# Spectral graph layer with residual and layer norm on 8 cores: the own rows of column block 7 are turned on TensorE during block 3 instead of arriving already turned

## The chip, the cores and the metric

The kernel runs on all 8 NeuronCores of one Trainium2 chip. Each core computes 512 of the 4096 output rows and reads the whole of the matrix `adj` for it; the cores don't talk to each other. The metric is the device time in microseconds of the slowest core.

## The reference

```python
def _L0_gnn_ref(x, evals, evecs, t):          # x 4096x128, evecs = adj 4096x4096, float32
    t_eff = jnp.clip(t[0], 1e-08, None)
    x_spec = jnp.einsum('nk,nc->kc', evecs, x)
    coefs = jnp.exp(-evals * t_eff)[:, None]
    return jnp.einsum('nk,kc->nc', evecs, coefs * x_spec)
x = _layernorm(x + _L0_gnn_ref(x, L0_gnn_evals, adj, L0_gnn_t), axis=-1)
```

So there are two products with the same matrix. The first sums over all 4096 rows of `adj`. The second needs only the core's own 512 rows of `adj`, but with the column index on the partitions, which is the transpose ("turned") of how the rows are read for the first product.

## The kernel before, in words

**Tiling.** The columns of `adj` are cut into nine blocks (`WIDTHS`: 256, seven times 512, 256). Block 0 is the first, block 8 (`LAST`) the last. A block's 4096 rows come in loads of 1 MB (`LOAD` = 2048 columns of float32 on 128 partitions), 8 per wide block and 4 per narrow one, 64 in all. A load is worked on in two chunks of 128x1024. Column tiles of 128 are numbered `kt` 0 to 31; block 7 holds `kt` 26 to 29.

**First product.** Every number is split into a high and a low part, to keep float32's precision with faster matmuls. ScalarE (ACT) makes the high part of a chunk (`split_high`, L484), VectorE (DVE) the low part (`split_low`, L568), each into one of six places (`SPLIT`). TensorE (PE) then runs `first_products`: for a chunk of a wide block six matmuls of 512 columns, high times high (L664), high times low (L665), low times high (L668), all added in the block's bank of PSUM (named `y_ps` or `turn_ps`).

**Second product.** When a block is complete, ACT copies its sums (`copy_y`), PE turns them (`turn_y`, L715), DVE scales them by the exponentials (`scale_y`, L589), ACT and DVE split them (`spectrum_high` L514, `spectrum_low` L596), and for each `kt` PE runs three matmuls with the turned own rows (`second_product`, L722, L723, L726). The turned own rows of a `kt`, 128x512, are split by `evict_high` (L496) and `evict_low` (L573) from where they wait.

**Where turned own rows come from.** The load that holds a block's own rows is `own_load(b)`.
- Blocks 0 to 4 (`EARLY`): it is sent near the start; PE turns it with four 128x128 transposes per `kt` (`turn`, L698), into one of two banks, in turn.
- Blocks 6 and 5 (`MIDWAY`): it is sent before its time, within block 1 and block 2 (`WITHIN`). Its two chunks go through the first product there; PE turns one `kt` after each of the next four chunks; ACT and DVE in turn copy a turned tile to the buffer `aside` (`park`, L500 and L578).
- Blocks 7 and 8 (`GIVEN`): the own rows come a second time, already turned, from the input `adj_turned` (1 MB for block 7, 0.5 MB for block 8), by `load_turned` (L407), the last transfers that SyncE (SP) issues before the output.

`aside` has five places. Blocks 7 and 8 use those of blocks 2 and 3 again (`ASIDE_BEFORE`).

**Order.** Each engine runs a fixed list, written by `plan()` in counts of chunks; the work beside the splits on ACT and DVE lags by `lead(c)`, up to four chunks. SP sends the loads in the order of `RING` into eight places (`RAW`) of the buffer `raw`: a load waits until the load that was eight before it has been split (L427), and, if that was one whose own rows PE turns, until they are turned (L430).

Of the kernel before, what the change touches and what calls it, by code (L numbers as in the profile page):

```python
# [37 lines left out]
LAST = BLOCKS - 1  # L38
# [5 lines left out]
AHEAD = 4  # L44
# [8 lines left out]
FIRST_KT = [s // P for s in STARTS] + [KT]  # L53
# [6 lines left out]
def own_load(b):  # L60
    return FIRST_LOAD[b] + OWN_AT[b]
# [5 lines left out]


EARLY = [1, 2, 3, 4]
MIDWAY = [6, 5]  # L70
WITHIN = {6: 1, 5: 2}
PARKED = [2, 3, 4] + MIDWAY


GIVEN = [7, LAST]


ASIDE_OF = {2: 0, 3: 1, 4: 2, 6: 3, 5: 4, 7: 0, LAST: 1}
ASIDE_BEFORE = {7: 2, LAST: 3}
# [7 lines left out]

MIDWAY_AT = [FIRST_LOAD[WITHIN[_b]] + 3 for _b in MIDWAY]

# [7 lines left out]
RING += [("adj", load) for load in range(FIRST_LOAD[1], LOADS) if ("adj", load) not in RING]  # L97
for _b, _load in zip(MIDWAY, MIDWAY_AT):
    RING.remove(("adj", own_load(_b)))
# [13 lines left out]
CHUNKS = len(CHUNK_TABLE)  # L113
# [7 lines left out]
def block_of_kt(kt):  # L121
    return max(b for b in range(BLOCKS) if FIRST_KT[b] <= kt)

TURN_ORDER = [_kt for _b in [0] + EARLY + MIDWAY for _kt in range(FIRST_KT[_b], FIRST_KT[_b + 1])]
PARK_ORDER = [_kt for _kt in TURN_ORDER if block_of_kt(_kt) in PARKED]
# [52 lines left out]
def plan():  # L180

    beside = {name: {} for name in ("turn_first", "turn", "park", "evict", "copy_y", "turn_y", "scale", "high", "low", "second")}

    def add(name, c, what):
        beside[name].setdefault(c, []).append(what)

    for kt, (first, leave) in enumerate(zip(TURN_FIRST, LEAVE_AT)):
        add("turn_first", first, kt)
        add("park" if block_of_kt(kt) in PARKED else "evict", leave, kt)
    for b in range(BLOCKS):  # L190
        after, tiles = END[b], WIDTHS[b] // P
        own = CHUNKS_OF[own_load(b)][0]
        for j in range(tiles):
            kt = FIRST_KT[b] + j
            if b in MIDWAY:
                add("turn", own + 1 + j, kt)
                add("park", own - 1 + j, kt)
            if b in PARKED or b in GIVEN:
                at_end = CHUNKS - AHEAD + (kt - FIRST_KT[GIVEN[0]]) // 2
                add("evict", at_end if b in GIVEN else END[b - 1] + 13 + j, kt)  # L200
        if b == LAST:
            continue

        copy, turn, scale, second = (-1, 3, 1, 7) if b == 0 else (2, 3, 5, 8) if b == LAST - 1 else (0, 5, 4, 11)
        add("copy_y", after + copy, b)
        add("turn_y", after + turn, b)
        add("scale", after + scale, b)
        add("high", after + scale + 1, b)
        add("low", after + scale + 1, b)
        for j in range(tiles):  # L210
            if b < LAST - 1 or j < 1:
                add("second", after + second + j, FIRST_KT[b] + j)
    return beside


def heat_layernorm(nc, x, adj, adj_turned, evals, t, out):
    beside = plan()

    with ExitStack() as ctx:
# [6 lines left out]
        def sem(name):  # L226
            return ctx.enter_context(nc.semaphore(name))
# [41 lines left out]
        x_loaded = [sem(f"x_loaded{k}") for k in range(len(X_PIECES))]  # L269
        turned_loaded = [sem(f"turned_loaded{b}") for b in GIVEN]  # L270
        spectrum_loaded = sem("spectrum_loaded")
# [19 lines left out]
        at_lo_ready = sem("at_lo_ready")  # L291
# [40 lines left out]
        def set_aside(kt):  # L332
            b = block_of_kt(kt)
            j = kt - FIRST_KT[b]
            return aside[:, ASIDE_OF[b], j * OWN:(j + 1) * OWN]

        def turn_bank(kt):

            return yt_ps[:] if TURN_ORDER.index(kt) % 2 == 1 else turn_ps[:, 0]

        def turned_tile(kt):
            b = block_of_kt(kt)
            return set_aside(kt) if b in GIVEN or b in PARKED else turn_bank(kt)

        def parked_there(sequencer, kt):

            n = PARK_ORDER.index(kt) + 1
            sequencer.wait_ge(parked_by_act, (n + 1) // 2)
            if n >= 2:
                sequencer.wait_ge(parked_by_dve, n // 2)  # L350
# [24 lines left out]
        def loaded(load, start):  # L375

            if load in HALVED:
                return halves_loaded[2 * HALVED.index(load) + start * 2 // LOAD], 16
            if load == LOADS - 1:
                return last_loaded[start * 4 // LOAD], 16  # L380
            at = RING.index(("adj", load))

            return raw_loaded[at % RAW], 16 * sum(at % RAW == k % RAW and RING[k][0] == "adj" and RING[k][1] not in HALVED for k in range(at + 1))

        def spectrum(parts, kt):
            b = block_of_kt(kt)
            j = kt - FIRST_KT[b]
            return parts[:, b % 2, j * C:(j + 1) * C]

        def last_half(k):  # L390

            return y_ps[:, k, :OWN // 2]
# [7 lines left out]
        def _(sp):  # L400
            def load_turned(b):
# [3 lines left out]
                width = OWN * WIDTHS[b] // P  # L405
                k = GIVEN.index(b)
                sp.dma_start(aside[:, ASIDE_OF[b], :width], adj_turned[k][:, :width]).then_inc(turned_loaded[k], 16)  # L407
# [59 lines left out]
        def _(act):  # L467
# [29 lines left out]

            def park(kt):
                act.wait_ge(turned, TURN_ORDER.index(kt) + 1)
                act.activation(set_aside(kt), turn_bank(kt), ACT.Copy).then_inc(parked_by_act, 1)  # L500

            def copy_y(b):
# [52 lines left out]
        def _(dve):  # L555
# [19 lines left out]

            def park(kt):
                dve.wait_ge(turned, TURN_ORDER.index(kt) + 1)
                dve.tensor_copy(set_aside(kt), turn_bank(kt)).then_inc(parked_by_dve, 1)  # L578

            def scale_y(b):  # L580
# [40 lines left out]
            for k in range(2):  # L621
                dve.wait_ge(last_done, k + 1)
                dve.tensor_tensor(half(o_sb, k), last_half(k), half(o_early, k), ALU.add).then_inc(o_summed, 1)
# [15 lines left out]
        def _(pe):  # L639
# [39 lines left out]
            def turn(kt):  # L679
# [4 lines left out]
                if j == 0 and b <= max(EARLY):  # L684

                    pe.wait_ge(*loaded(own_load(b), 0 if b == 0 else LOAD // 2))
                if b in MIDWAY:

                    if TURN_ORDER.index(kt) % 2 == 1:
                        pe.wait_ge(s_scaled, WITHIN[b])  # L690
                    parked_there(pe, TURN_ORDER[TURN_ORDER.index(kt) - 2])
# [10 lines left out]
            def turn_y(b):  # L702
# [7 lines left out]
                for a in MIDWAY:  # L710
                    if WITHIN[a] == b:

# [16 lines left out]
            def last_products(k):  # L729

                pe.wait_ge(s_hi_ready, BLOCKS)
                for kt in range(FIRST_KT[LAST], KT):
                    pe.wait_ge(at_lo_ready, kt + 1)
                    pe.matmul(last_half(k), spectrum(s_hi, kt), half(at_hi[:, kt % TURNED], k),
                              start=kt == FIRST_KT[LAST], stop=False)
                    pe.matmul(last_half(k), spectrum(s_hi, kt), half(at_lo[:, kt % TURNED], k), start=False, stop=False)
                pe.wait_ge(s_lo_ready, BLOCKS)
                for kt in range(FIRST_KT[LAST], KT):
                    last = pe.matmul(last_half(k), spectrum(s_lo, kt), half(at_hi[:, kt % TURNED], k),
                                     start=False, stop=kt == KT - 1)  # L740
                last.then_inc(last_done, 1)
# [39 lines left out]
def build_program():  # L781
    nc = bass.Bass("TRN2", target_bir_lowering=False, num_devices=CORES, dynamic_dma_scratch_size=1024)

    def dram(name, shape, kind):
        return nc.dram_tensor(name, shape, F32, kind=kind).ap()

    heat_layernorm(nc, dram("x", [P * NT * C], "ExternalInput"), dram("adj", [LOADS, P * (LOAD + 4 * PAD)], "ExternalInput"),
                   dram("adj_turned", [len(GIVEN), P, LOAD], "ExternalInput"),
                   dram("evals", [P, KT], "ExternalInput"), dram("t", [P, 1], "ExternalInput"),
                   dram("out", [P, OT, C], "ExternalOutput"))  # L790
    return nc
# [33 lines left out]
```

## Time and profile before

| | |
|---|---|
| runs of the kernel before | 235.37 us median, 234.4 to 235.53, 3 runs |
| the profiled execution | 237.15 us, its slowest core (5) has a span of 235.5 us |
| spans of the 8 cores in it | 232.6 to 235.5 us |
| TensorE clock granted | 0.996 to 1.000 of full speed on every core |
| busy on core 5 | PE 226.8 us, DVE 187.9 us, ACT 162.5 us |
| bytes moved by core 5 | 71.30 MB |

A time is that of one whole execution. The span is from the first to the last instruction of a core, so the profiled execution holds 1.65 us outside the span of its slowest core. PE's busy time comes from records whose ends are modelled and overlap, so the pace of matmuls is read from start to start in the rows of time.

### The profile page before, as it was taken

The numbers are of one execution on the slowest core, as the hardware profiler recorded it, in microseconds if no ns is written. First come the engines' busy times: TensorE is split into PE (matmuls) and PEld (weight loads), VectorE is DVE, ScalarE is ACT, GpSimd is POOL, SyncE is SP. The second block draws the span as 40 slices with busy tenths as digits, with TensorE's granted clock in tenths as the row PEclk, the third lists the DMA queues.
The fourth block names the chain that finished last, engine by engine and source line by source line (L and its number), as shares of the span: only waits on it lengthen the run. The fifth ranks groups of instructions, "written<-read, shape, count | busy, mean of one in ns | idle before, by whom it ended". The sixth has DMA issues, their size and how long they took to land.

```text
span 235.5 us, 3915 instructions; the slowest of 8 cores (232.6 to 235.5 us)
## 1 busy us (share of the span) xinstructions
PE 226.8 (96%) x1117; PEld 184.2 (78%) x1117; DVE 187.9 (80%) x210; ACT 162.5 (69%) x203; POOL 1.1 (0%) x8
## 2 busy tenths in 40 slices
PE   7889999999999999999999999999999999999993
PEld 5556998877877778888888888888886888889972
DVE  0238799877778699799879987997799899888945
ACT  2147689866667686887769768875787787778722
POOL 1000000000000000000000000000000000000000
PEclk9999999999999999999999999999999999999999
DMA  4899999999999999999999999999999999998001
GB/s 118 273 319 338 332 332 328 344 333 337 334 320 344 344 316 319 344 341 341 328 338 328 345 328 334 349 323 334 347 333 319 345 335 335 331 318 327 13 0 45
DMA packets 11251, 71.30 MB, mean 303 GB/s; under 512 B 1504, under 2 KB 1760, under 8 KB 3168
## 3 DMA queue, kind: packets, MB, share of 16 engines
q1 hardware_dynamic: 10800, 70.91, 90.0%
q8 instruction: 10, 0.16, 0.3%
q10 hardware_dynamic: 432, 0.15, 0.2%
q14 instruction: 9, 0.07, 0.1%
HBM read 70.80 MB, written 0.26 MB: 302 GB/s over the span
## 4 chain that ended last, share of the span: by engine, by line
PE 63%; DMA 21%; ACT 5%; DVE 5%; issue 2%; SPq 2%; ACTq 0%; DVEq 0%
DMA raw<-adj 21%; PE turn_ps L668 13%; PE turn_ps L664 13%; PE turn_ps L665 13%; PE y_ps L668 5%; PE y_ps L664 4%; PE y_ps L665 4%; ACT a_hi L484 3%; DVE a_lo L568 3%; PE o_ps L722 3%; PE o_ps L723 3%; PE o_ps L726 3%; SPq L414 2%; PE yt_ps L715 1%; ACT L526 1%
## 5 line engine op out<-in xcount | busy, mean ns | idle before, releaser
L568 DVE TENSOR_TENSOR a_lo<-raw,a_hi 128x1024 fp32r<-128x1024 f32 (+1 forms) x125 | 146.5, 1204 | 27.0 <-ACT a_hi L484 25.9
L484 ACT ACTIVATE a_hi<-raw 128x1024 fp32r<-128x1024 f32 (+1 forms) x125 | 124.9, 1038 | 40.2 <-DMA raw<-adj 35.9
L664 PE MATMUL turn_ps<-a_hi,x_hi 128*128 128x512 f32 (+1 forms) x156 | 57.6, 375 | 0.1
L665 PE MATMUL turn_ps<-a_hi,x_lo 128*128 128x512 f32 (+1 forms) x156 | 56.5, 368 | 0.0
L668 PE MATMUL turn_ps<-a_lo,x_hi 128*128 128x512 f32 (+1 forms) x156 | 44.0, 369 | 0.2 <-DVE a_lo L568 0.2
L664 PE MATMUL y_ps<-a_hi,x_hi 128*128 128x512 f32 (+1 forms) x120 | 43.7, 372 | 0.0
L665 PE MATMUL y_ps<-a_hi,x_lo 128*128 128x512 f32 (+1 forms) x120 | 42.9, 365 | 0.0
L668 PE MATMUL y_ps<-a_lo,x_hi 128*128 128x512 f32 (+1 forms) x120 | 33.5, 370 | 0.9 <-DVE a_lo L568 0.7
L664 PEld LDWEIGHTS turn_ps<-a_hi,x_hi 128*128 128x128 f32 x156 | 29.4, 189 | 5.0 <-issue 0.5
L665 PEld LDWEIGHTS turn_ps<-a_hi,x_lo 128*128 128x128 f32 x156 | 29.4, 189 | 4.6
L668 PEld LDWEIGHTS turn_ps<-a_lo,x_hi 128*128 128x128 f32 x156 | 27.5, 189 | 6.0 <-issue 1.3
L664 PEld LDWEIGHTS y_ps<-a_hi,x_hi 128*128 128x128 f32 x120 | 22.6, 188 | 4.2 <-issue 0.7
L668 PEld LDWEIGHTS y_ps<-a_lo,x_hi 128*128 128x128 f32 x120 | 20.6, 188 | 6.6 <-issue 3.3
L665 PEld LDWEIGHTS y_ps<-a_hi,x_lo 128*128 128x128 f32 x120 | 22.6, 189 | 3.4
L573 DVE TENSOR_TENSOR at_lo<-aside,at_hi 128x512 fp32r<-128x512 f32 x26 | 17.5, 684 | 0.0
L496 ACT ACTIVATE at_hi<-aside 128x512 fp32r<-128x512 f32 x26 | 15.6, 615 | 0.0
L573 DVE TENSOR_TENSOR at_lo<-turn_ps,at_hi 128x512 fp32r<-128x512 f32 x3 | 2.1, 691 | 13.1 <-ACT at_hi L496 13.1
L514 ACT ACTIVATE s_hi<-ys_sb 128x512 fp32r<-128x512 f32 (+1 forms) x9 | 5.3, 585 | 9.8 <-DVE ys_sb L589 9.8
L722 PE MATMUL o_ps<-at_hi,s_hi 128*128 128x512 f32 x30 | 12.0, 398 | 0.0
L723 PE MATMUL o_ps<-at_lo,s_hi 128*128 128x512 f32 x30 | 11.7, 390 | 0.0
L726 PE MATMUL o_ps<-at_hi,s_lo 128*128 128x512 f32 x30 | 11.5, 390 | 0.0
L698 PEld LDWEIGHTS turn_ps<-ident,raw 128*128 128x128 f32 x52 | 6.3, 142 | 4.9 <-issue 4.0
(63 smaller groups left out, 135.5 us busy)
## 6 DMA issues: line engine op xcount, KB each, us to landing
raw<-adj SPq DMA_DIRECT2D x61, 1024.0 KB, 20.9
raw<-adj SPq DMA_DIRECT2D x4, 512.0 KB, 9.1
raw<-x SPq DMA_DIRECT2D x1, 1024.0 KB, 15.6
raw<-adj SPq DMA_DIRECT2D x4, 256.0 KB, 17.3
aside<-adj_turned SPq DMA_DIRECT2D x1, 1024.0 KB, 19.2
raw<-x SPq DMA_DIRECT2D x1, 768.0 KB, 23.0
aside<-adj_turned SPq DMA_DIRECT2D x1, 512.0 KB, 19.9
ys_sb<-x SPq DMA_DIRECT2D x1, 256.0 KB, 6.7
```

What stands on the lines that cost most here:

```text
L484: act.activation(split_chunk(a_hi, c), raw_chunk(c), ACT.Copy).then_inc(a_hi_ready, 1)
L496: act.activation(at_hi[:, kt % TURNED], turned_tile(kt), ACT.Copy).then_inc(at_hi_ready, 1)
L514: act.activation(s_hi[:, b % 2, :WIDTHS[b]], s_sb[:, :WIDTHS[b]], ACT.Copy).then_inc(s_hi_ready, 1)
L568: dve.tensor_tensor(split_chunk(a_lo, c), raw_chunk(c), split_chunk(a_hi, c).bitcast(F32), ALU.subtract).then_inc(a_lo_ready, 1)
L573: dve.tensor_tensor(at_lo[:, kt % TURNED], turned_tile(kt), at_hi[:, kt % TURNED].bitcast(F32), ALU.subtract).then_inc(at_lo_ready, 1)
L664: pe.matmul(y, x_hi[:, n], hi[:, columns], start=c == BEGIN[b] and i == 0, stop=False)
L665: pe.matmul(y, x_lo[:, n], hi[:, columns], start=False, stop=False)
L668: last = pe.matmul(y, x_hi[:, n], lo[:, columns], start=False, stop=c == END[b] - 1 and i == len(tiles) - 1)
L698: last = pe.transpose(turn_bank(kt)[:, u * P:(u + 1) * P], raw[:, place(own_load(b)), start:start + P], ident[:])
L722: pe.matmul(o_ps[:], spectrum(s_hi, kt), at_hi[:, kt % TURNED], start=False, stop=False)
L723: pe.matmul(o_ps[:], spectrum(s_hi, kt), at_lo[:, kt % TURNED], start=False, stop=False)
L726: pe.matmul(o_ps[:], spectrum(s_lo, kt), at_hi[:, kt % TURNED], start=False, stop=kt == FIRST_KT[LAST] - 1).then_inc(second_done, 1)
```

## The change

Block 7 goes from `GIVEN` to `MIDWAY`, with `WITHIN` 3. Its own load, number 56, is sent before load 23 of block 3, both chunks run through the first product there, PE turns the four tiles after the next four chunks, and ACT and DVE put them aside, in block 2's place. Before each of these copies stands a new wait, `wait_for_aside`, for block 2's tiles to have been split out of that place. The 1 MB transfer of block 7 from `adj_turned` is gone; block 8's 0.5 MB stays. Because block 7 is now in `PARKED`, its four evicts move as well: from after the last split to the usual place, 13 chunks into the block that follows the one before.

```diff
-MIDWAY = [6, 5]
-WITHIN = {6: 1, 5: 2}
+MIDWAY = [6, 5, 7]
+WITHIN = {6: 1, 5: 2, 7: 3}
 PARKED = [2, 3, 4] + MIDWAY
-GIVEN = [7, LAST]
+GIVEN = [LAST]
...
             if b in PARKED or b in GIVEN:
-                at_end = CHUNKS - AHEAD + (kt - FIRST_KT[GIVEN[0]]) // 2
+                at_end = CHUNKS - AHEAD + (kt - FIRST_KT[LAST - 1]) // 2
                 add("evict", at_end if b in GIVEN else END[b - 1] + 13 + j, kt)
...
+        def wait_for_aside(sequencer, kt):
+
+            b = block_of_kt(kt)
+            if b in ASIDE_BEFORE:
+                sequencer.wait_ge(at_lo_ready, FIRST_KT[ASIDE_BEFORE[b] + 1])
...
             def park(kt):
                 act.wait_ge(turned, TURN_ORDER.index(kt) + 1)
+                wait_for_aside(act, kt)
                 act.activation(set_aside(kt), turn_bank(kt), ACT.Copy).then_inc(parked_by_act, 1)
...
             def park(kt):
                 dve.wait_ge(turned, TURN_ORDER.index(kt) + 1)
+                wait_for_aside(dve, kt)
                 dve.tensor_copy(set_aside(kt), turn_bank(kt)).then_inc(parked_by_dve, 1)
```

On PE, in block 3, the products of four chunks stood in a row before, ahead of the first tile of block 2's second product. Before:

```order
350 L664 MATMUL turn_ps<-a_hi,x_hi 128x512
351 L665 MATMUL turn_ps<-a_hi,x_lo 128x512
352 L664 MATMUL turn_ps<-a_hi,x_hi 128x512
353 L665 MATMUL turn_ps<-a_hi,x_lo 128x512
354 L668 MATMUL turn_ps<-a_lo,x_hi 128x512 x2
355 L664 MATMUL turn_ps<-a_hi,x_hi 128x512
356 L665 MATMUL turn_ps<-a_hi,x_lo 128x512
357 L664 MATMUL turn_ps<-a_hi,x_hi 128x512
358 L665 MATMUL turn_ps<-a_hi,x_lo 128x512
359 L668 MATMUL turn_ps<-a_lo,x_hi 128x512 x2
```

In the changed kernel the same place on PE reads:

```order
345 L706 MATMUL turn_ps<-ident,raw 128x128 x4
346 L672 MATMUL turn_ps<-a_hi,x_hi 128x512
347 L673 MATMUL turn_ps<-a_hi,x_lo 128x512
348 L672 MATMUL turn_ps<-a_hi,x_hi 128x512
349 L673 MATMUL turn_ps<-a_hi,x_lo 128x512
350 L676 MATMUL turn_ps<-a_lo,x_hi 128x512 x2
351 L706 MATMUL yt_ps<-ident,raw 128x128 x4
352 L672 MATMUL turn_ps<-a_hi,x_hi 128x512
353 L673 MATMUL turn_ps<-a_hi,x_lo 128x512
354 L672 MATMUL turn_ps<-a_hi,x_hi 128x512
```

Four transposes (L706, which is L698 of before) stand after each of four chunks, 16 in all; nothing else on PE is added.

On ACT, at the end of the last block, the splits of block 8 stood in a row before, and all six evicts of blocks 7 and 8 behind them:

```order
102 L484 ACTIVATE a_hi<-raw 128x1024 x12
103 L484 ACTIVATE a_hi<-raw 128x512
104 L507 ACTIVATE ys_sb<-turn_ps 128x512
105 L484 ACTIVATE a_hi<-raw 128x512 x3
106 L496 ACTIVATE at_hi<-aside 128x512 x2
107 L514 ACTIVATE s_hi<-ys_sb 128x512
108 L496 ACTIVATE at_hi<-aside 128x512 x4
109 L507 ACTIVATE ys_sb<-turn_ps 128x256
```

In the changed kernel (L490 is L484 of before, L502 is L496, L514 is L507, L521 is L514):

```order
106 L502 ACTIVATE at_hi<-aside 128x512
107 L490 ACTIVATE a_hi<-raw 128x1024
108 L502 ACTIVATE at_hi<-aside 128x512
109 L490 ACTIVATE a_hi<-raw 128x1024
110 L502 ACTIVATE at_hi<-aside 128x512
111 L490 ACTIVATE a_hi<-raw 128x512
112 L502 ACTIVATE at_hi<-aside 128x512
113 L514 ACTIVATE ys_sb<-turn_ps 128x512
114 L490 ACTIVATE a_hi<-raw 128x512 x3
115 L521 ACTIVATE s_hi<-ys_sb 128x512
116 L502 ACTIVATE at_hi<-aside 128x512 x2
```

Block 7's four evicts now stand between the last splits; only block 8's two are left behind them. DVE's list moves in the same way.

## Rows read from the trace of the kernel before

**Rows 1.** The page's busy line, and spans and granted clock of three cores.

```profile
PE 226.8 (96%) x1117; PEld 184.2 (78%) x1117; DVE 187.9 (80%) x210; ACT 162.5 (69%) x203; POOL 1.1 (0%) x8
...
core 0: 234.7 us, clock 0.999
...
core 5: 235.5 us, clock 1.000
core 6: 235.0 us, clock 0.997
```

**Rows 2.** Windows of core 5: length; busy by engine, PEclk, DMA share, GB/s.

```profile
44.00:70.00 26.00, 25.76 (x118) 19.93 (x116) 19.89 (x20) 16.88 (x20) 0.00 (x0) 1.00 0.99 330
...
107.00:130.00 23.00, 23.00 (x106) 19.03 (x105) 20.17 (x21) 17.71 (x22) 0.00 (x0) 1.00 1.00 335
130.00:175.00 45.00, 45.00 (x204) 37.25 (x203) 39.30 (x41) 34.04 (x41) 0.00 (x0) 1.00 1.00 336
...
185.00:218.00 33.00, 33.00 (x169) 28.18 (x168) 29.86 (x30) 25.69 (x31) 0.00 (x0) 1.00 0.97 330
```

**Rows 3.** Who waited for whom on core 5, whole span: total, times, longest.

```profile
ACT a_hi L484 <- DMA raw<-adj: 35.9, 38, 1.8
```

**Rows 4.** PE in time, block 2, where block 5's own rows are turned (core 5).

```profile
81.18 0.39 PE L664 MATMUL y_ps<-a_hi,x_hi 128*128 128x512 f32 x1
...
82.54 0.60 PE L698 MATMUL turn_ps<-ident,raw 128*128 128x128 f32 x4
...
86.87 0.48 PE L664 MATMUL turn_ps<-a_hi,x_hi 128*128 128x512 f32 x1
...
88.69 0.48 PE L664 MATMUL turn_ps<-a_hi,x_hi 128*128 128x512 f32 x1
...
90.17 0.40 PE L722 MATMUL o_ps<-at_hi,s_hi 128*128 128x512 f32 x1
```

**Rows 5.** PE in time, block 3, the same five chunks without turns (core 5).

```profile
108.34 0.40 PE L664 MATMUL turn_ps<-a_hi,x_hi 128*128 128x512 f32 x1
...
115.16 0.39 PE L722 MATMUL o_ps<-at_hi,s_hi 128*128 128x512 f32 x1
```

**Rows 6.** Copies to `aside` (ns min/median/max); ACT and DVE in block 3.

```profile
L500 ACT ACTIVATE aside<-turn_ps x10: 573/598/602, 19.4 to 87.2; 128x512 f32<-128x512 f32 x10
L578 DVE COPY aside<-yt_ps x10: 682/684/684, 20.8 to 90.1; 128x512 f32<-128x512 f32 x10
```

```profile
106.50 2.01 ACT L484 ACTIVATE a_hi<-raw 128x1024 fp32r<-128x1024 f32 x2 [0.89 <-DMA raw<-adj]
...
108.81 0.68 DVE L589 TENSOR_TENSOR ys_sb<-yt_ps,coef 128x512 f32<-128x512 f32 x1
```

**Rows 7.** PE in time on core 5 from 177.8 us, two chunks.

```profile
177.80 0.39 PE L664 MATMUL y_ps<-a_hi,x_hi 128*128 128x512 f32 x1
...
180.60 0.70 PE L668 MATMUL y_ps<-a_lo,x_hi 128*128 128x512 f32 x2 [0.17 <-DVE a_lo L568]
181.14 0.39 PE L664 MATMUL y_ps<-a_hi,x_hi 128*128 128x512 f32 x1
```

**Rows 8.** SP's issue of the turned rows, and the transfers' time to landing.

```profile
199.52 3.97 SPq L407 DMA_DIRECT2D aside<-adj_turned  x2
```

```profile
aside<-adj_turned SPq DMA_DIRECT2D x1, 1024.0 KB, 19.2
```

**Rows 9.** The last stage of core 5 in time: ACT's first evicts, DVE's last, PE's use.

```profile
219.47 1.14 ACT L496 ACTIVATE at_hi<-aside 128x512 fp32r<-128x512 f32 x2
...
220.27 0.68 DVE L589 TENSOR_TENSOR ys_sb<-yt_ps,coef 128x512 f32<-128x512 f32 x1
...
224.13 0.40 PE L722 MATMUL o_ps<-at_hi,s_hi 128*128 128x512 f32 x1
```

**Rows 10.** Waits of core 0 from 205 us on.

```profile
ACT at_hi L496 <- DMA aside<-adj_turned: 1.9, 1, 1.9
...
PEld o_ps L726 <- issue: 0.6, 1, 0.6
```

## The prediction

> **What bounds the kernel now.** I read the cores first, then the windows, then the waits, then the rows in time. The cores [rows 1] show a full clock everywhere and core 5 as the slowest, with core 6 half a microsecond behind and core 0 0.3 us behind that, so what the change does on these three decides the metric. The windows of core 5 [rows 2] show two engines at their limit at once: from 107 us on the DMA share is 0.97 to 1.00 at 330 to 336 GB/s, and PE is busy for 23.00 of 23.00, 45.00 of 45.00 and 33.00 of 33.00 us. Which of them sets the end? ACT waits 38 times for data to land, 35.9 us in all [rows 3]: the splits run at the pace of the transfers. But PE takes what is split without a pause. Its pace is in the rows in time: in block 3 five chunks take 115.16 - 108.34 = 6.82 us, 1.36 us each, from start to start [rows 5], which is six matmuls of 0.227 us with nothing between. The one break that I find on core 5 behind 107 us is at 180 us: two chunks take 181.14 - 177.80 = 3.34 us instead of 2.73, 0.6 us more, the record's 0.17 us of it named as a wait for the low part [rows 7]. So behind block 2 the transfers keep just ahead of PE, and the length of PE's list sets the end. What is added to that list is paid, less what fills such a break.
>
> **The change, part by part.**
>
> *The turns.* Four times four transposes are added on PE, in block 3. The nearest rows are the same work in block 2: four transposes start at 82.54 [rows 4], and a chunk with a turn ahead of the next takes 88.69 - 86.87 = 1.82 us against 1.36, so a turn costs 0.46 us on PE's list (four transposes of 0.11 us, and a few hundredths for the first matmul behind them). Four turns: 4 x 0.46 = 1.84 us. The whole stretch says the same from above: 81.18 to 90.17 is 8.99 us for five chunks and four turns, 2.17 us over block 3's 6.82 us for the same five chunks. The 0.3 us more is one wait of the second turn, whose bank is free only when DVE has scaled block 1. In block 3 DVE does that scaling at 108.81 to 109.49 [rows 6], and the second turn would come at about 109.72 + 0.46 + 1.36 = 111.5 us, so I leave this wait out. Bounds: 1.8 and 2.2 us; I take 1.8.
>
> [...] The four transposes of 82.54 last 0.60 us together and the next matmul starts 0.36 us after the first of them [rows 4]. [...]
>
> *The copies aside.* ACT gets two of 0.60 us and DVE two of 0.68 us [rows 6], 1.2 and 1.4 us, each behind a turn. They delay the splits behind them. ACT comes to the first copy before PE has turned the tile: its last split ahead of the copy ends at 106.50 + 2.01 = 108.5 us [rows 6] and the turn at about 109.7 + 0.46 = 110.2, so ACT stands up to 1.7 us, and up to 1 us again at the third. What is queued behind it is the split of the next chunks, which PE needs at 113.8 us and 115.6 us with the turns already in its list; those splits would be ready at about 113.5 and 115.3 us. That is close but in time, since PE itself is later by 0.46 us per turn. Cost 0 on core 5; if it misses, the price is bounded by block 1, where PE's busy time in 44 to 70 us misses the window by 26.00 - 25.76 = 0.24 us [rows 2] and the pauses between its matmuls add up to some more. I take 0 and keep 0.5 us for the upper end. DVE has room: 20.17 of 23.00 us [rows 2] plus 1.4.
>
> *The new wait* for block 2's place: those tiles are split at chunks 45 to 48 of the plan (four chunks later on the engines), the first copy comes at chunk 57. It is met, 0 us.
>
> *The order of loads.* Load 56 is sent in block 3 and not in block 7, 64 loads as before, so blocks 4 to 6 shift by two chunks and block 7 starts when it did. The place in `raw` is held until the fourth turn, some five chunks longer than by the split. SP then sends later by some microseconds, as it did in blocks 1 and 2; with a load taking about 20 us from issue to landing at 3.1 us of transfer each (1.05 MB at 335 GB/s), six are under way, and one late leaves five. 0 us.
>
> *The removed transfer.* 1 MB at 335 GB/s is 3.1 us of the DMA engines. But SP issues it at 199.5 us, behind the last piece of `adj`, and it lands 19.2 us later, at 218.7 us [rows 8]. No load stands behind it but block 8's turned rows. Who waited for it? On core 5 nobody: ACT takes it at 219.47 us right behind its last split, PE uses it at 224.13 us without a wait, 0 us [rows 9]. On core 0 ACT waits 1.9 us for it and PE then loses about 0.6 us [rows 10]; that is gained back there.
>
> *The four evicts* of block 7 move from 219.5 us and later to between the splits of block 8. DVE has some 10 us of splits there and 4 x 0.6 us come in, of which its waits for landings take about 1 us; its last low part moves from 220.3 us [rows 9] to about 221.7, and PE needs it behind the three matmuls that begin at 224.13 us, at 224.8 us before and 1.3 us later now. Then DVE scales block 7 at about 222.3 us, ACT splits it by 223 and PE wants it at 225.4. Hidden, with more than 2 us to spare. What stands behind is shorter by four evicts, but PE did not wait for those.
>
> *The sum.* Core 5: +1.8 us of turns, -0.5 us since a PE that is later by 1.8 us does not pause at 180 us (0.6 less the 0.1 us that a turned `y` always costs there). +1.3 us, span 236.8. Core 6: 235.0 + 1.8 less its own short breaks, of about the same size (an estimate), 236.3. Core 0: 234.7 + 1.8 - 0.6 = 235.9. So core 5 stays the slowest, and the profiled execution of 237.15 us would be 238.45. It stands 1.8 us over the median of the runs shown; on the median 235.37 + 1.3 = **236.7 us**. Its own range: 1.2 us (more breaks filled) to 2.2 us with the bank's wait and nothing filled, 236.4 to 237.6.
>
> **The rivals.**
>
> *A, faster: the transfers set the end.* In every window the DMA share is 0.97 to 1.00 [rows 2] and the splits wait for landings [rows 3]. If the last product waited for the stream, 3.1 us less of it would come through in full and the turns would lie in PE's pauses: 235.4 - 3.1 = 232.3 us. It decides if PE has at least 1.8 us of pauses behind block 3 and if the removed 1 MB stands ahead of something PE waits for. Against it: PE's windows are full, and SP's row puts the transfer behind all of `adj`. A smaller form, the turned rows' landing as on core 0, gives 0.6 us at most. The Trainium skill points this way (Perfetto Trace Analysis, Identifying the Most-Contended Engine): matmul busy time overstates PE, so judge it by its weight loads, here 78%, and take the engine with the higher share, which is the DMA at 336 GB/s; relieving it would be the 3.1 us. Whether that holds here is seen from PE's pace from start to start, which is without pause.
>
> *B, no change: the turns are hidden.* Core 5's PE lies only about 1 us behind the splits in block 3. In executions where the stream is a little slower than in this one, PE pauses more often and a PE that is later loses fewer pauses. With 1.2 us or more filled, the change is +0 to +0.6 us: 235.4 to 236.0. For it: the break at 180 us is on the slowest core, and breaks make a core the slowest. Against: only 0.6 us of them is there behind the turns.
>
> *C, slower by more: ACT stands before the first and third copies, and the splits come too late.* Place: chunks 57 to 60. Price: two stands of 1.7 and 1.0 us, of which PE's later list covers 1.8, and the waits recur with DVE's copies: about +1 us on top of 1.8, without the break filled, so 235.4 + 2.8 = 238.2 us. It decides when the low part of a chunk is ready later than PE's own delay. For it: margins of 0.3 us in my reckoning. Against: block 2 does the same with PE closer to the splits and lost 0.3 us.
>
> That the change does not do what it says is excluded by the order of the instructions.
>
> **How the numbers follow.** Forecast 0.52, B 0.26, C 0.14, A 0.08. This kernel's measurement tells about 0.5%, 1.2 us, from no change. Faster comes from A: 0.08. Slower comes from C and from that part of the forecast that lies above 236.55, about 0.38: 0.52. The rest of the forecast and B are within: 0.40. The range leaves A out and takes in B with the 0.4 us by which runs lie below the median, and C: 235.0 to 238.2.
>
> **What would show it.** In the profile after, on core 5 or whichever is slowest: sixteen more transposes in block 3 with chunks of 1.82 us there; PE later by 1.8 us at the first second product of block 2; no pause of PE at 180 us; the same DMA share up to about 215 us and its end 3 us sooner; ACT no longer waiting for turned rows before 220 us. The prediction is wrong if PE shows pauses for low parts right behind the turns (C), if PE is on time again by block 6 (B), or if landings of `adj` come sooner than before (A).

## The result and the profile after

The changed kernel takes 236.64 us (median of 9 runs, 236.04 to 237.85), the kernel before in the same sessions 235.17 us (234.4 to 236.27). The ratio is 1.0068, 95% interval 1.0049 to 1.0088: 1.5 us slower. Two further comparisons on other chips gave 1.0041 [1.0018, 1.0063] and 1.0061 [1.0039, 1.0083].

The page of the profile after, and its cores, answer to [rows 1]. Its own time is 236.64 us.

```profile
span 235.1 us, 3974 instructions; the slowest of 8 cores (233.4 to 235.1 us)
...
PE 226.1 (96%) x1133; PEld 186.0 (79%) x1133; DVE 189.5 (81%) x212; ACT 163.4 (70%) x205; POOL 1.1 (0%) x8
```

```profile
core 4: 235.1 us, clock 0.998
core 5: 234.7 us, clock 0.999
core 6: 234.9 us, clock 0.995
```

The 16 transposes are there (1133 matmuls against 1117), and the span is nevertheless *shorter* than the 235.5 us of before. Both are single executions, and the spread from one to the next (234.4 to 236.27 us for the kernel before) is as large as the effect. So the two must be compared piece by piece. The windows of core 4, the slowest in this execution, answer to [rows 2]; the columns are the same:

```profile
44.00:70.00 26.00, 25.93 (x122) 20.54 (x121) 21.48 (x22) 17.76 (x21) 0.00 (x0) 1.00 1.00 341
...
107.00:130.00 23.00, 23.00 (x111) 19.03 (x110) 20.86 (x22) 18.09 (x23) 0.00 (x0) 1.00 1.00 339
130.00:175.00 45.00, 45.00 (x204) 37.26 (x203) 40.37 (x41) 35.05 (x42) 0.00 (x0) 1.00 1.00 339
...
185.00:218.00 33.00, 33.00 (x171) 28.25 (x170) 30.22 (x33) 25.24 (x32) 0.00 (x0) 1.00 0.81 269
```

PE is as full as before. In the last window the DMA share falls from 0.97 to 0.81: the stream is through sooner, and nobody is faster for it.

PE in time in block 3, where the turns now stand, answers to [rows 4] and [rows 5] (L706 is the transpose, L730 the first matmul of block 2's second product):

```profile
106.42 0.40 PE L672 MATMUL turn_ps<-a_hi,x_hi 128*128 128x512 f32 x1
...
107.80 0.60 PE L706 MATMUL turn_ps<-ident,raw 128*128 128x128 f32 x4
108.15 0.48 PE L672 MATMUL turn_ps<-a_hi,x_hi 128*128 128x512 f32 x1
...
109.63 0.60 PE L706 MATMUL yt_ps<-ident,raw 128*128 128x128 f32 x4
109.98 0.48 PE L672 MATMUL turn_ps<-a_hi,x_hi 128*128 128x512 f32 x1
...
115.12 0.40 PE L730 MATMUL o_ps<-at_hi,s_hi 128*128 128x512 f32 x1
```

A chunk with its turn takes 109.98 - 108.15 = 1.83 us, and the five chunks take 115.12 - 106.42 = 8.70 us against 6.82 us in [rows 5]: 1.88 us more. At 178 us, where core 5 had its pause [rows 7], the same two chunks take 180.50 - 177.78 = 2.72 us on this core 4, with no pause:

```profile
177.78 0.39 PE L672 MATMUL y_ps<-a_hi,x_hi 128*128 128x512 f32 x1
...
180.50 0.39 PE L672 MATMUL y_ps<-a_hi,x_hi 128*128 128x512 f32 x1
```

ACT in block 3, in time (L507 is the copy aside, L521 the split of block 2's scaled sums, L490 the split of a chunk), with the idle time before an instruction and what ended it:

```profile
108.55 0.60 ACT L507 ACTIVATE aside<-turn_ps 128x512 f32<-128x512 f32 x1 [2.59 <-PE turn_ps L706]
109.04 0.62 ACT L521 ACTIVATE s_hi<-ys_sb 128x512 fp32r<-128x512 f32 x1
109.56 2.00 ACT L490 ACTIVATE a_hi<-raw 128x1024 fp32r<-128x1024 f32 x2
112.21 0.60 ACT L507 ACTIVATE aside<-turn_ps 128x512 f32<-128x512 f32 x1 [0.65 <-PE turn_ps L706]
```

ACT does stand before the first copy, for 2.59 us, and before the third, for 0.65 us. The splits behind it are late, but PE's chunks follow each other at the regular distance throughout, as the 8.70 us above show.

SP sends what is left of the turned rows at 196.07 us, 3.5 us sooner than in [rows 8], and ACT takes them at 221.00 us without a wait for them (L502 is the evict, L514 the copy of block 8's sums, for which ACT then waits on PE):

```profile
196.07 2.53 SPq L413 DMA_DIRECT2D aside<-adj_turned  x1
```

```profile
221.00 1.13 ACT L502 ACTIVATE at_hi<-aside 128x512 fp32r<-128x512 f32 x2
225.22 0.39 ACT L514 ACTIVATE ys_sb<-turn_ps 128x256 f32<-128x256 f32 x1 [3.08 <-PE turn_ps L676]
```

**One cut through all traces.** The start of block 3 lies anywhere between 94.8 and 98.6 us from core to core and execution to execution, in all kernels. From there on, PE's list decides. For each core I took the starts of the first matmul of three chunks from the trace, counted in the plan's order: chunk 48 (block 3 begins), 64 and 129 (the last); the end is the start of SP's wait for the output to land (L453, in the changed kernel L459), which lies some 0.3 us before the end of the span. Each number is in us over the 8 cores of one profiled execution:

| kernel | chunk 48 to 64 | 64 to 129 | 129 to end | 48 to end, median (range) |
|---|---|---|---|---|
| before | 24.95 to 25.31 | 100.89 to 101.66 | 10.4 | 136.8 (136.3 to 137.1) |
| changed | 26.83 to 26.88 | 100.89 to 100.90 | 10.5 | 138.3 (138.2 to 138.4) |
| changed, 2nd | 26.83 to 26.88 | 100.89 to 101.11 | 10.6 | 138.3 (138.2 to 138.6) |
| changed, 3rd | 26.83 to 26.88 | 100.89 to 100.90 | 10.5 | 138.3 (138.3 to 138.6) |

Where PE does not pause, its list takes 24.95 us from chunk 48 to 64 before and 26.83 to 26.88 us in the changed kernel: the turns cost 1.9 us in block 3 on every core. Of the pauses of PE that the cores before had (up to 0.4 us in block 3, up to 0.8 us behind it), none is left but 0.2 us on one core of the second trace.

The difference of the medians is 1.5 us, and so is the measured one. That the two agree so closely is in part chance. The median of the kernel before comes from one execution; two variants below whose PE runs the same list from chunk 48 on have 136.5 us (the transfer alone) and 136.3 us (the early transposes). The timed executions say how the 1.5 us comes about: a core's span grows by 1.7 to 1.9 us on average, the slowest core lies less far above the others, and the time outside the spans is 0.15 us less.

### The profile page after: what moved, and what is told of

The parts are those of the page before. It is cut to its first block, busy times and chain, and to the rows that moved or that the text cites. A ratio compares the mean times of both kernels' runs of the same rounds, so it can differ in the third digit from the quotient of the medians.

```text
span 235.1 us, 3974 instructions; the slowest of 8 cores (233.4 to 235.1 us)
## 1 busy us (share of the span) xinstructions
PE 226.1 (96%) x1133; PEld 186.0 (79%) x1133; DVE 189.5 (81%) x212; ACT 163.4 (70%) x205; POOL 1.1 (0%) x8
## 4 chain that ended last, share of the span: by engine, by line
PE 83%; DMA 6%; ACT 4%; DVE 2%; issue 2%; SPq 1%; ACTq 0%; DVEq 0%
PE turn_ps L672 13%; PE turn_ps L673 13%; PE turn_ps L676 13%; PE y_ps L676 10%; PE y_ps L672 9%; PE y_ps L673 9%; DMA raw<-adj 6%; PE o_ps L730 3%; PE o_ps L731 3%; PE o_ps L734 3%; ACT a_hi L490 2%; PE yt_ps L706 2%; PE turn_ps L706 2%; PE yt_ps L723 2%; ACT x_hi L481 1%
## 5 line engine op out<-in xcount | busy, mean ns | idle before, releaser
L490 ACT ACTIVATE a_hi<-raw 128x1024 fp32r<-128x1024 f32 (+1 forms) x125 | 124.9, 1038 | 31.9 <-DMA raw<-adj 27.3
L502 ACT ACTIVATE at_hi<-aside 128x512 fp32r<-128x512 f32 x26 | 15.9, 614 | 0.0
L507 ACT ACTIVATE aside<-turn_ps 128x512 f32<-128x512 f32 x12 | 7.1, 593 | 8.4 <-PE turn_ps L706 8.4
L521 ACT ACTIVATE s_hi<-ys_sb 128x512 fp32r<-128x512 f32 (+1 forms) x9 | 5.2, 581 | 10.2 <-DVE ys_sb L597 10.2
L730 PE MATMUL o_ps<-at_hi,s_hi 128*128 128x512 f32 x30 | 12.0, 399 | 0.0
```

The costliest lines, as they stand in the source:

```text
L490: act.activation(split_chunk(a_hi, c), raw_chunk(c), ACT.Copy).then_inc(a_hi_ready, 1)
L502: act.activation(at_hi[:, kt % TURNED], turned_tile(kt), ACT.Copy).then_inc(at_hi_ready, 1)
L730: pe.matmul(o_ps[:], spectrum(s_hi, kt), at_hi[:, kt % TURNED], start=False, stop=False)
```

## The experiments

Each of the twelve runs was timed in five rounds against the kernel before on the same chip. Beside the ratio I give the mean span: the spans of all eight cores averaged, over all timed executions. It is steadier than the time, which follows the slowest core alone. The runs shared three sessions on three chips, with a mean span of the kernel before of 234.07, 232.71 and 232.68 us, and a fourth for the last (232.43 us). Theory T is that of the prediction: the cost is the length of the turns on TensorE's list, less the pauses that they fill, and the transfer is worth nothing at the end of the queue.

**First session: the turns alone, the transfer alone.**

The changed kernel again:

> The changed kernel once more, beside the others. Both theories: ratio to before 1.005 to 1.009, since it was 1.0068.

Measured: 1.0041 [1.0018, 1.0063], mean span +1.7 us. The ratio lies below what was expected, though its interval reaches into it. On this chip the kernel before was slower (237.28 us), with its slowest core 1.5 us above the mean of the eight.

The turns alone, on the kernel before:

```diff
                 for kt in beside["turn"].get(c, []):
                     turn(kt)
+                if 55 <= c < 59:
+                    for u in range(OT):
+                        pe.transpose(turn_ps[:, 0, u * P:(u + 1) * P], ident[:], ident[:])
```

> The kernel before, with only sixteen transposes more on TensorE, four after each of four chunks of block 3, of constant data into a bank that nobody reads; the 1 MB of turned rows still comes by transfer, nothing is put aside. Theory T (the whole cost is the turns' length on TensorE's list, 1.8 us less at most 0.6 us of pauses filled): +1.3 to +1.8 us, as the changed kernel. Rival C (the cost is that ScalarE and VectorE stand before their copies): 0 to +0.3 us, as there are no copies. Rival A (the transfers set the end): 0 us.

Measured: 1.0059 [1.0033, 1.0086], mean span +1.5 us, and 26.8 to 26.9 us from chunk 48 to 64 on all cores, as in the changed kernel. PE in time on its core 2 (L758 is the idle transpose):

```profile
109.06 0.60 PE L758 MATMUL turn_ps<-ident 128*128 128x128 f32 x4
109.41 0.48 PE L664 MATMUL turn_ps<-a_hi,x_hi 128*128 128x512 f32 x1
...
111.24 0.48 PE L664 MATMUL turn_ps<-a_hi,x_hi 128*128 128x512 f32 x1
```

Again 1.83 us for a chunk with a turn, without a copy, a new wait or a changed order of loads. From chunk 48 to the end the cores take 138.1 to 138.2 us, 0.1 us less than in the changed kernel. So the transposes alone reproduce the cost within the intervals; rival C, by which the copies cost, expected at most 0.3 us.

The transfer alone, taken from the kernel before:

```diff
-                width = OWN * WIDTHS[b] // P
+                width = 16 if b == 7 else OWN * WIDTHS[b] // P
```

> The kernel before, with block 7's transfer of turned rows cut from 128x2048 to 128x16, so that 1 MB less is moved and the output of block 7's second product is not the reference's; nothing is turned in its place. Theory T: 0 us, at most -0.6 us in executions whose slowest core is one that waited for the turned rows. Rival A: about -3.1 us, which is 1.05 MB at 335 GB/s.

Measured: 0.9996 [0.9972, 1.0020], mean span -0.1 us. The windows of its core 7 show that the transfer is gone: the share from 185 to 218 us is 0.87, not the 0.97 of [rows 2].

```profile
185.00:218.00 33.00, 33.00 (x172) 28.25 (x171) 27.94 (x28) 24.52 (x30) 0.00 (x0) 1.00 0.87 299
```

3.1 us of transfer are away and nothing moves: rival A is refuted in this place. The Trainium skill (Perfetto Trace Analysis, Identifying the Most-Contended Engine) advises judging PE by its weight loads (78% in [rows 1]) and the DMA by how much of the memory's bandwidth it uses, and relieving the more loaded one first, which rival A took to be the DMA. This run does not bear that out for the last transfer of the queue.

The transfer put back into the changed kernel:

```diff
+            sp.dma_start(aside[:, ASIDE_OF[4]], adj_turned[1]).then_inc(unused_loaded, 16)
             for b in GIVEN:
                 load_turned(b)
+            sp.wait_ge(unused_loaded, 16)
```

> The changed kernel, with the 1 MB transfer put back at the same place on SyncE's queue, into a place of aside that is free and that nobody reads. Theory T: as the changed kernel, within 0.3 us, +0.3 us at most since block 8's turned rows now land 3 us later. Rival A: +3.1 us over the changed kernel, so 1.02 against before.

Measured: 1.0073 [1.0047, 1.0099], mean span +1.9 us, against 1.0041 and +1.7 us for the changed kernel beside it; the intervals overlap. Seven cores take 138.3 to 138.6 us from chunk 48 to the end, as without the transfer. The eighth, core 6, takes 140.7 us: 0.6 us are pauses at 160 us, and 1.6 us are lost at one place near the end, before PE turns the sums of block 7. ACT has waited for a late landing there, then works without a pause through splits and moved evicts (L505), and only behind them comes its copy of these sums (L517), for which PE stands:

```profile
216.03 1.06 ACT L493 ACTIVATE a_hi<-raw 128x1024 fp32r<-128x1024 f32 x1 [1.37 <-DMA raw<-adj]
...
219.50 0.62 ACT L505 ACTIVATE at_hi<-aside 128x512 fp32r<-128x512 f32 x1
220.03 0.58 ACT L517 ACTIVATE ys_sb<-turn_ps 128x512 f32<-128x512 f32 x1
```

```profile
220.85 0.63 PE L726 MATMUL yt_ps<-ident,ys_sb 128*128 128x128 f32 x4 [1.40 <-ACT ys_sb L517]
```

The 0.2 us on one core of the second trace of the changed kernel is lost at the same place, there without the transfer. Whether the transfer made the landing on core 6 late was not separated. It is far from the 3.1 us of rival A in any case.

**Second session: more of it, less of it, and its side effects.**

Twice the turns, on the kernel before: as above with `55 <= c < 63`.

> The kernel before, with thirty-two idle transposes in block 3, four after each of eight chunks. Theory T: 3.7 us on TensorE's list less 0.5 us of pauses, +3.1 to +3.7 us, ratio 1.013 to 1.016. A theory by which transposes lie under other work (rival B): under +1.2 us.

Measured: 1.0197 [1.0171, 1.0223], a time 4.7 us longer, but a mean span of only +3.8 us. From chunk 48 to 64 the cores take 28.7 to 28.8 us, 3.8 us over the list without pauses, twice the 1.9 us of the sixteen. The time is above what was expected, and was repeated (below).

Three quarters of block 7's transposes left out of the changed kernel, copies and waits kept:

```diff
-                for u in range(OT):
+                for u in range(OT - 1 if b == 7 else 0, OT):
```

> The changed kernel, with twelve of block 7's sixteen transposes left out, one of four per tile kept (the output of block 7's second product is not the reference's); all copies, waits and the order of loads stay. Theory T: 1.3 us less than the changed kernel (twelve of 0.11 us), so 0 to +0.4 us against before. Rival C: the copies and their waits are still there, so +1 us and more against before.

Measured: 1.0016 [1.0000, 1.0032], mean span +0.8 us. From chunk 48 to 64 all cores take 25.8 us, 1.1 us less than the changed kernel and 0.8 us more than the list before. PE in time on core 6:

```profile
108.05 0.27 PE L706 MATMUL turn_ps<-ident,raw 128*128 128x128 f32 x1
108.07 0.48 PE L672 MATMUL turn_ps<-a_hi,x_hi 128*128 128x512 f32 x1
...
109.57 0.48 PE L672 MATMUL turn_ps<-a_hi,x_hi 128*128 128x512 f32 x1
```

A chunk takes 1.36 us without a transpose, 109.57 - 108.07 = 1.50 us with one and 1.83 us with four. ACT stands before the first copy here too, 2.0 us (core 6, who waited for whom from 95 to 120 us):

```profile
ACT aside L507 <- PE turn_ps L706: 2.0, 1, 2.0
```

The copies and this wait are there and more than half of the cost in block 3 is gone. Of the 0.8 us that are left, the four transposes are 4 x 0.14 = 0.56 us. The rest is lost at the fourth tile and just behind it, where PE needs low parts that DVE has only just finished:

```profile
110.64 1.23 DVE L575 TENSOR_TENSOR a_lo<-raw,a_hi 128x1024 fp32r<-128x1024 f32 x1 [0.26 <-ACT a_hi L490]
...
112.06 0.64 PE L676 MATMUL turn_ps<-a_lo,x_hi 128*128 128x512 f32 x2
```

This one is done at 111.87 us, and PE's first product with it starts at 112.06; the next is as close. That PE waits for them is read from these times, as the trace names no wait. In the changed kernel, where each turn is 0.33 us longer, block 3 takes what it takes with the turns alone (26.8 to 26.9 us), so there the standing ACT costs nothing.

Block 7's evicts back behind the last split:

```diff
-                add("evict", at_end if b in GIVEN else END[b - 1] + 13 + j, kt)
+                add("evict", at_end if b >= 7 else END[b - 1] + 13 + j, kt)
```

> The changed kernel, with block 7's four evicts put back behind the last split, where they stood before. Theory T: as the changed kernel, within 0.3 us, since TensorE waits for neither. A rival that charges the moved evicts: 0.5 to 1 us faster than the changed kernel.

Measured: 1.0085 [1.0049, 1.0120], mean span +2.1 us. The changed kernel was not timed beside it, so the times leave some tenths undecided. In the trace the cut is the changed kernel's to 0.1 us: 26.9, 100.9, 10.6, 138.3 us. The moved evicts bring nothing, and cost nothing where the last loads land in time; where they landed late, PE stood behind them (0.2 us on one core of the second trace, 1.6 us on core 6 above).

The copies two chunks later:

```diff
-                add("park", own - 1 + j, kt)
+                add("park", own + (1 if b == 7 else -1) + j, kt)
```

> The changed kernel, with the four copies aside two chunks later in ScalarE's and VectorE's lists, so that they no longer stand before the turns. Theory T: as the changed kernel, within 0.3 us; if the copies come too late for the banks, TensorE waits in block 3 and it is up to 1.5 us slower. Rival C: 0.5 to 1.5 us faster than the changed kernel.

Measured: 1.0085 [1.0061, 1.0108], mean span +2.5 us; chunk 48 to 64 now takes 26.8 to 28.4 us. PE waits for its bank instead, as in this row of core 5, where the fourth turn comes 1.22 us late:

```profile
114.35 0.63 PE L706 MATMUL yt_ps<-ident,raw 128*128 128x128 f32 x4 [1.22 <-DVE aside L586]
```

So the early copies, before which ACT stands, are the better place here: in the changed kernel ACT's wait is free, and PE's is not.

**Third session: the place decides.**

> The changed kernel a third time, beside the two others. Theory T: 1.004 to 1.009 against before. In its trace every core takes 138.2 to 138.6 us from the first product of block 3 to the end, as in the two traces of it so far, against 136.3 to 137.1 us on the cores of the kernel before.

Measured: 1.0061 [1.0039, 1.0083], mean span +1.9 us, and the cut in the table above.

Block 7's turned rows sent amid the stream, in the kernel before:

```diff
+                if (what, number) == ("adj", FIRST_LOAD[5]):
+                    load_turned(7)
                 if at >= RAW:
                     wait_for_place(at)
...
-            for b in GIVEN:
-                load_turned(b)
+            load_turned(LAST)
```

> The kernel before, with block 7's 1 MB of turned rows sent ahead of block 5's first load and not behind the last load of adj. Theory T (the stream keeps only just ahead of TensorE, so only its place behind all of adj makes the transfer free): the loads behind it land 3.1 us later, of which TensorE's lag of about 1 us takes some, so +1 to +3 us against before, as dear as the turns or dearer. A rival by which a transfer of 1 MB is free wherever it stands (the eight loads in flight hide it): 0 us.

Measured: 1.0099 [1.0066, 1.0132], 2.4 us, mean span +2.0 us: no better than turning. From chunk 64 to 129 the cores take 101.9 to 103.7 us instead of 100.9. On its core 5 from 130 us on, one wait of ACT for a load is 4.4 us long, where the longest in the whole span of [rows 3] was 1.8, and PE is no longer full (windows of the same core):

```profile
ACT a_hi L485 <- DMA raw<-adj: 17.6, 17, 4.4
```

```profile
130.00:175.00 45.00, 44.41 (x193) 34.41 (x192) 37.92 (x38) 33.51 (x40) 0.00 (x0) 1.00 1.00 339
```

The same 1 MB is free behind the last load and costs 2.4 us in the middle.

Sixteen idle transposes in the first 35 us, on the kernel before:

```diff
+                if 4 <= c < 8:
+                    for u in range(OT):
+                        pe.transpose(o_ps[:, u * P:(u + 1) * P], ident[:], ident[:])
                 for kt in beside["turn_first"].get(c, []):
                     turn(kt)
```

> The kernel before, with sixteen idle transposes on TensorE as in e1, but after four of the chunks 3 to 7, in the first 35 us, where TensorE waits for landings. Theory T: 0 to +0.3 us, since there the transfers set the pace. A rival by which turns cost their length anywhere on TensorE: +1.3 to +1.8 us.

Measured: 1.0010 [0.9991, 1.0030], mean span +0.3 us. The same work that costs 1.9 us in block 3 is nearly free where PE waits for landings. From block 3 on PE of this run, whose list there is that of the kernel before, does not pause on any core (24.95 to 24.97 and 100.9 us), so how much it pauses changes from execution to execution.

**Twice the turns, again.**

> The kernel before with thirty-two idle transposes in block 3 once more, as the first time gave 4.7 us in the times and 3.3 us from block 3 to the end in the trace. Theory T (only TensorE's list): +3.1 to +3.7 us, 1.013 to 1.016. If the first result stands, 1.018 or more, something beside the list costs a microsecond.

Measured: 1.0184 [1.0155, 1.0212], 4.8 us by the medians (239.61 and 234.81); mean span +3.7 us. The first result stands, so a microsecond is not on PE's list. It lies outside the spans: the time less the span of the slowest core is 1.7 us in all 85 executions of the kernel before in these sessions (1.63 to 1.77) and in the variants with sixteen transposes more (1.65 to 1.76), but 2.3 to 2.8 us in the ten with thirty-two. In the changed kernel it is 1.54 us (29 executions, 1.50 to 1.60), 0.15 us *less* than before. What makes it so was not tried.

## Why the prediction was right, and where its steps were off

The direction and the mechanism held, and the size nearly: +1.3 us predicted, +1.5 us measured. That 236.7 and 236.64 us are so close is partly luck: the kernel before stood at 235.4 us then and at 235.2 over all runs, and two terms that the sum did not have nearly cancel (about 0.15 us more in the last stage, 0.15 us less outside the spans). Point by point:

- **What bounds.** PE's list behind block 2, with the transfers just ahead of it. The turns alone, the transfer alone and the quarter turns show it from three sides.
- **The turns.** 1.84 us predicted, 1.9 us measured in block 3 on every core. The second turn's wait of 0.3 us did not come. The Trainium skill (TensorE: Matmul & The Clock Gate, Part 4: PE-mode transpose) gives about 275 ns for a 128x128 transpose in one kernel. The record of one is as long here (0.27 us in the row of the quarter turns). But they overlap, so this length is not what one costs in this stream: four start 0.11 us apart, and a chunk with one is 0.14 us longer, with four 0.47 us.
- **The copies aside.** Cost 0, right, but with a wrong size inside: ACT stood 2.59 us before the first, where I had worked out 1.7. About 0.3 us of that is a misreading, as the copy starts 0.75 us after the first transpose (107.80 and 108.55 us) and I had taken 0.46. The rest is the core: on core 5 before, PE reached this place 1.2 us after the end of ACT's last split (109.72 and 108.51 us), on core 4 after 1.8 us (107.80 and 105.96 us). From core to core ACT stands 1.65 to 3.16 us in the three traces of the changed kernel, and PE's pace is the same on all.
- **The new wait, the order of loads.** 0 each, and the trace shows no wait for either.
- **The four evicts.** 0 in most executions. The step looked at DVE and the second product and left out ACT's copy of block 7's sums, before which the evicts now stand. On 23 of 24 cores of the changed kernel PE did not wait for it; on one it lost 0.2 us, and on core 6 of the run with the transfer put back 1.6 us.
- **The removed transfer.** 0 us, shown alone. What core 0 had lost to it [rows 10], 0.8 us of pause at 222 us by the starts of its chunks where I had read 0.6, is gone, but core 0 was not the slowest.
- **The pauses filled.** I took 0.5 us, from one pause of core 5. That pause was 0.6 us: the 0.1 us that I left on the list for a turned `y` is not there, as no transposes stand at this place and the two chunks take 2.72 us in the changed kernel. From 48 to the end the medians are 136.8 and 138.3 us, so 2.0 us (1.9 of turns and 0.15 in the last stage) less 0.5 us. But that 0.5 us is what one execution had; mean spans that grow by 1.7 and 1.9 us leave only 0.1 to 0.3 us of it. That the time grew by less still has to do with the slowest core, beside the 0.15 us outside the spans: it lay 1.5 and 1.1 us over the mean of the eight before, and 0.9 and 0.8 us in the changed kernel beside it. That fits rival B in part, a slowest core that loses fewer pauses, but it is argued from the spans: no trace of the kernel before was taken in those sessions, and the 0.4% of the first of them is not clear of the 0.6 to 0.7% of the other comparisons.
- **The range.** The forecast's own range began at 236.4 us; 235.4 + 1.2 is 236.6. The result lies in it either way.
- **The absolute numbers of the profile.** This step missed: I put core 5 at 236.8 us, as the slowest, and the profiled execution at 238.45 us. It was core 4 at 235.1 and 236.64 us. I had carried core 5's slow first 98 us over as if they belonged to the core; they belong to the execution (block 3 begins there at 98.3 us in the trace of before, at 96.0 in that of after, and the slowest core changes from trace to trace).

## What to carry to other kernels

Where two engines run level, ask of a saved transfer what stands behind it in its queue, and of an added instruction whether its engine has pauses at that place: here 1 MB at the end of the queue was worth nothing and amid the stream 2.4 us, and sixteen transposes were nearly free in the first 35 us and took 1.9 us later. Ask as well what of another engine's list now stands behind the moved work: it costs nothing until that engine is late. Share of busy time gives neither answer; the pace from start to start does. When single executions scatter by more than the effect, cut the trace at an instruction behind the scatter and compare from there.

## What the runs showed beside

- The time outside the spans depends on the program: 1.69 us before, 1.54 us after, 2.65 us with thirty-two idle transposes (medians). No row of a trace shows it, and it was a fifth of what those thirty-two cost.
- The last stage, from chunk 129 to the end, takes 10.4 us in the trace of the kernel before and with the turns alone, and 10.5 to 10.6 us in those of the changed kernel, also with the evicts put back; the cause is open.
- In the changed kernel nearly all the scatter of an execution comes before block 3: its start lies at 94.9 to 98.6 us, and what follows varies by 0.4 us. In the run with early transposes all eight cores took 25.3 us from chunk 16 to 32 and 100.9 us from 64 to 129, PE's bare list.
